# Pair-interaction tower on eight cores: paced gathers, GpSimd adds for the last field, and eight couples transposed by VectorE and ScalarE

### Which function is being tuned?

```python
e = jnp.stack([tbl_0[ids[:, 0]], ..., tbl_39[ids[:, 39]]], axis=1)      # (2048, 40, 64)
# all 780 pairs i < j of the 40 fields:
z = jnp.einsum('bie,fie,bif->bi', e[:, rowidx], param, e[:, colidx])   # param (64, 780, 64)
h = jnp.concatenate([z, dense_ctx], axis=1)                            # (2048, 796)
h = jnp.maximum(h @ W_top1 + b_top1, 0.0)                              # 512
h = jnp.maximum(h @ W_top2 + b_top2, 0.0)                              # 256
return h @ W_top3
```

### Which lines change?

Four parts. Gathers five to ten each wait until four more one-hot matrices are made, and have no spacer behind them; spacers start after the tenth. The five items of the last field join those whose halves GpSimd adds, so that their burst has 10 matmuls instead of 20. Couples 12 to 19 are no longer transposed by TensorE: VectorE transposes the staged 128x256 tile in squares of 32x32, six items ahead instead of three, and ScalarE copies the squares to their places in `pT` with 16 copies of 32 partitions x 64 columns, and then fills `p4` (and `q_last`) from `pT`. A gather that reuses a stage of such a couple would wait for its square transpose.

```diff
--- before.py
+++ after.py
@@ -39,8 +39,12 @@
 CTX_ROW = 112
 EARLY_COUPLES, EARLY_LEAD, TURN_LEAD = 6, 1, 3
 TURNED_BEHIND_BURSTS = 8
+
+SQUARED_FROM, SQUARE, SQUARE_LEAD = 12, 32, 6
 W1_FROM = 10
-WARM_UP, WARM_KEEP, SPACED_FROM, SPACER = 5, 3, 3, 200
+WARM_UP, WARM_KEEP = 5, 3
+
+PACED_FROM, ONEHOTS_EACH, SPACED_FROM, SPACER = 4, 4, 10, 200
 
 
 def pair_index(i, j):
@@ -86,7 +90,7 @@
             adds[F] = [quads[(2 * i + 1) * len(quads) // (2 * ADDS_EACH)] for i in range(ADDS_EACH)]
             a += ADD_WINDOW
     quads = [m for m in range(a, FIRST_LAST) if ITEMS[m].kind == "quad"]
-    return adds, [m for i, m in enumerate(quads) if i % 5 != 4]
+    return adds, [m for i, m in enumerate(quads) if i % 5 != 4] + list(range(FIRST_LAST, NI))
 
 
 ADDS, LATE_ADDS = plan_adds()
@@ -170,7 +174,7 @@
     for n in BURSTS[x][1]:
         if ITEMS[n].kind == "last":
             for t, (v, row) in enumerate(PLACES[n]):
-                parts[v] += [(n, v, h, t, row) for h in range(2)]
+                parts[v] += [(n, v, h, t, row) for h in range(sums_of(n))]
         else:
             v, row = PLACES[n]
             parts[v] += [(n, v, h, None, row) for h in range(sums_of(n))]
@@ -225,6 +229,7 @@
         looked_f16 = sb("looked_f16", [NL, WIDE + P * NL], F16)
         looked_tables = sb("looked_tables", [P, 2 * NL, SLICES, E])
         stage = sb("stage", [P, STAGES, BLOCKS, 2, E])
+        squares = sb("squares", [P, 2, BLOCKS, 2 * E])
         pT = sb("pT", [P, COUPLES, B])
         p4 = sb("p4", [P, QUADS, 2, B])
         q_last = sb("q_last", [E, B])
@@ -284,6 +289,7 @@
         onehot_used = sem("onehot_used")
         gathered = [sem(f"gathered{i}") for i in range(STAGES)]
         turned = sem("turned")
+        squared = sem("squared")
         p_ready = sem("p_ready")
         p4_ready = sem("p4_ready")
         q_last_ready = sem("q_last_ready")
@@ -304,9 +310,9 @@
 
         turn_before = {}
         for F in range(COUPLES):
-            lead = EARLY_LEAD if F < EARLY_COUPLES else TURN_LEAD
+            lead = EARLY_LEAD if F < EARLY_COUPLES else TURN_LEAD if F < SQUARED_FROM else SQUARE_LEAD
             n = max(FIRST_ITEM[F] - lead, 0)
-            if F >= TURNED_BEHIND_BURSTS:
+            if TURNED_BEHIND_BURSTS <= F < SQUARED_FROM:
                 behind = [b + 1 for b, _ in BURSTS if n - 2 <= b + 1 < FIRST_ITEM[F]]
                 n = min(behind, key=lambda b: abs(b - n), default=n)
             turn_before.setdefault(n, []).append(F)
@@ -364,11 +370,17 @@
             done = made = 0
             for n, F in enumerate(GATHERED_COUPLES):
                 if n >= STAGES:
-                    pool.wait_ge(turned, n - STAGES + 1)
+                    G = GATHERED_COUPLES[n - STAGES]
+                    if G < SQUARED_FROM:
+                        pool.wait_ge(turned, n - STAGES + 1)
+                    else:
+                        pool.wait_ge(squared, G - SQUARED_FROM + 1)
                 halves = [(m, t) for m in ADDS[F] for t in range(2)]
                 for y in range(2 * BLOCKS):
                     c, x = y // 2, y % 2
                     f = 2 * F + x
+                    if PACED_FROM <= done < SPACED_FROM:
+                        pool.wait_ge(onehot_made, ONEHOTS_EACH * (done - PACED_FROM + 1))
                     pool.indirect_dma_start(
                         out=stage[:, n % STAGES, c, x, :], out_offset=None, in_=tables[f][:, :],
                         in_offset=bass.IndirectOffsetOnAxis(ap=idx[:, c, ORDER[f]:ORDER[f] + 1], axis=0),
@@ -410,21 +422,40 @@
                     act.wait_ge(turned, GATHERED_COUPLES.index(F) + 1)
                 values = turned_values(F)
                 act.copy(pT[:, F, :], values).then_inc(p_ready, 1)
-                if 2 * F + 1 == LAST_FIELD:
-                    act.copy(q_last[:, :], values[E:P, :]).then_inc(q_last_ready, 1)
                 for x in range(2):
                     to = HALF * (2 * (F % 2) + x)
                     for h in range(2):
                         copied = act.copy(p4[to:to + HALF, F // 2, h, :], values[E * x + HALF * h:E * x + HALF * (h + 1), :])
                 copied.then_inc(p4_ready, 1)
 
+            def place_squares(F):
+                k = F - SQUARED_FROM
+                act.wait_ge(squared, k + 1)
+                for j in range(P // SQUARE):
+                    to = pT[SQUARE * j:SQUARE * (j + 1), F, :].rearrange("p (c i b) -> p c i b", c=BLOCKS, b=SQUARE)
+                    for i in range(P // SQUARE):
+                        copied = act.copy(to[:, :, i, :], squares[SQUARE * i:SQUARE * (i + 1), k % 2, :,
+                                                                  SQUARE * j:SQUARE * (j + 1)])
+                copied.then_inc(p_ready, 1)
+                act.wait_ge(p_ready, F + 1)
+                if 2 * F + 1 == LAST_FIELD:
+                    act.copy(q_last[:, :], pT[E:P, F, :]).then_inc(q_last_ready, 1)
+                for x in range(2):
+                    to = HALF * (2 * (F % 2) + x)
+                    for h in range(2):
+                        copied = act.copy(p4[to:to + HALF, F // 2, h, :], pT[E * x + HALF * h:E * x + HALF * (h + 1), F, :])
+                copied.then_inc(p4_ready, 1)
+
             def take_z(g):
                 act.wait_ge(reduced, 1 + CLOSING[g])
                 act.copy(zs[:, g, :], z[:, :]).then_inc(z_taken, 1)
 
             for n in range(NI):
                 for F in turn_before.get(n, ()):
-                    take_couple(F)
+                    if F < SQUARED_FROM:
+                        take_couple(F)
+                    else:
+                        place_squares(F)
                 for x in bursts_after.get(n, ()):
                     if x in CLOSING:
                         take_z(GROUPS[x])
@@ -451,6 +482,14 @@
                         dve.wait_ge(onehot_used, i - ONEHOTS + 1)
                     dve.tensor_scalar(onehot[:, i % ONEHOTS, :], looked_ids[:, n, :],
                                       row_of[:, t:t + 1], None, ALU.is_equal).then_inc(onehot_made, 1)
+
+            def square(F):
+                n, k = GATHERED_COUPLES.index(F), F - SQUARED_FROM
+                dve.wait_ge(gathered[n % STAGES], 16 * 2 * BLOCKS * (n // STAGES + 1))
+                if k >= 2:
+                    dve.wait_ge(p_ready, F - 1)
+                dve.transpose(squares[:, k % 2, :, :].rearrange("p c e -> p (c e)"),
+                              stage[:, n % STAGES, :, :, :].rearrange("p c x e -> p (c x e)")).then_inc(squared, 1)
 
             def products(n):
                 item = ITEMS[n]
@@ -478,6 +517,8 @@
                 for F in turn_before.get(n, ()):
                     if F in LOOKED_COUPLES:
                         make_onehots(F)
+                    elif F >= SQUARED_FROM:
+                        square(F)
                 if n:
                     products(n - 1)
             products(NI - 1)
@@ -578,7 +619,8 @@
                 pe.matmul(turn[:, 0:B], zeros[:, 0:P], zeros, start=True, stop=True)
             for n in range(NI):
                 for F in turn_before.get(n, ()):
-                    turn_couple(F)
+                    if F < SQUARED_FROM:
+                        turn_couple(F)
                 if n < 2:
                     pe.wait_ge(ids_ready, min(2 * n + 2, NL))
                 bilinear(n)
```

### What did one profiled run look like?

How to read it: one execution, slowest core, us unless ns; L and a number is a source line. 1 busy time by engine, 2 the same in 40 slices (tenths; PEclk the granted TensorE clock), 3 DMA queues, 4 the chain that set the end, 5 groups by cost and what they waited for, 6 DMA issues and landing times.

```text
span 194.1 us, 4069 instructions; the slowest of 8 cores (191.8 to 194.1 us)
## 1 busy us (share of the span) xinstructions
PE 187.0 (96%) x1396; PEld 113.3 (58%) x1396; DVE 135.3 (70%) x139; ACT 44.3 (23%) x118; POOL 131.5 (68%) x154
## 2 busy tenths in 40 slices
PE   6999989999998998999999999999999999999995
PEld 5554445465555646475575476556566565658682
DVE  1499598776588597677997868959888799930000
ACT  3433424533312303042003030040304000010032
POOL 3798888888984877859787866897787579000000
PEclk9999999999999999999999999999999999999999
DMA  4988713333443354545346443324132200000000
GB/s 62 271 209 199 241 22 100 109 80 118 129 128 91 101 184 169 186 135 201 104 124 224 125 122 121 129 57 151 37 111 97 102 27 2 3 0 0 0 3 0
DMA packets 9110, 20.74 MB, mean 107 GB/s; under 512 B 2305, under 2 KB 2582, under 8 KB 9090
## 3 DMA queue, kind: packets, MB, share of 16 engines
q1 hardware_dynamic: 6578, 18.19, 28.6%
q0 software_dynamic: 2048, 2.10, 6.4%
q10 hardware_dynamic: 464, 0.19, 0.4%
HBM read 20.47 MB, written 0.00 MB: 105 GB/s over the span
## 4 chain that ended last, share of the span: by engine, by line
PE 92%; DVE 4%; issue 2%; ACT 0%; DVEq 0%; ACTq 0%
PE T L529 47%; PE z L550 19%; PE turn L499 7%; DVE prod L471 3%; PE turn L562 3%; PE T L562 3%; PE turn L509 3%; PE z L499 2%; PE turn L571 2%; PE T L603 2%; PE T L547 1%; PE turn L578 1%; PE T L575 1%; PE T L609 1%; PE T L565 0%
## 5 line engine op out<-in xcount | busy, mean ns | idle before, releaser
L471 DVE TENSOR_TENSOR prod<-T,p 128x1024 f32<-128x1024 f32 x95 | 110.1, 1217 | 25.2 <-PE T L529 24.8
L529 PE MATMUL T<-pT,w 64*128 64x256 f32 x780 | 101.7, 391 | 2.4 <-DVE prod L471 1.9
L529 PEld LDWEIGHTS T<-pT,w 64*128 64x128 f32 x780 | 74.4, 186 | 27.4 <-issue 23.2
L372 POOL DMA_INDIRECT stage<-tbl,idx x64 | 61.4, 960 | 12.9 <-issue 4.4
L550 PE MATMUL z<-prod,consts_sb 128*32 128x512 f32 x300 | 37.8, 599 | 0.0
L392 POOL TENSOR_TENSOR prod<-prod 128x512 f32<-128x512 f32 x24 | 30.0, 1273 | 8.2 <-DVE prod L471 8.2
L382 POOL TENSOR_TENSOR prod<-prod 128x256 f32<-128x256 f32 x32 | 23.6, 736 | 11.4 <-DVE prod L471 10.9
L412 ACT COPY pT<-turn 128x256 f32<-128x256 f32 x17 | 6.3, 373 | 93.3 <-PE turn L509 81.3
L418 ACT COPY p<-turn 32x256 f32<-32x256 f32 x68 | 24.6, 362 | 0.8
L452 DVE TENSOR_SCALAR prod<-prod,row_of_sb 128x512 f32<-128x512 f32 x32 | 18.5, 654 | 4.3 <-ACT prod L404 4.3
L550 PEld LDWEIGHTS z<-prod,consts_sb 128*32 128x32 f32 x300 | 7.9, 109 | 17.8 <-issue 17.8
(11 more groups left out here) (40 smaller groups left out, 58.4 us busy)
## 6 DMA issues: line engine op xcount, KB each, us to landing
w<-param SPq DMA_DIRECT2D x25, 512.0 KB, 3.5
looked_tables<-tbl SPq DMA_DIRECT2D x8, 224.0 KB
w_sb<-w SPq DMA_DIRECT2D x7, 256.0 KB
stage<-tbl,idx POOLq DMA_INDIRECT x64
w<-param SPq DMA_DIRECT2D x2, 256.0 KB, 6.1
w_sb<-w SPq DMA_DIRECT2D x1, 512.0 KB
looked_tables<-tbl SPq DMA_DIRECT2D x8, 26.0 KB
w<-param SPq DMA_DIRECT2D x1, 128.0 KB, 2.0
```

The source lines that it names most:

```text
L372: pool.indirect_dma_start(out=stage[:, n % STAGES, c, x, :], out_offset=None, in_=tables[f][:, :], in_offset=bass.IndirectOffsetOnAxis(ap= ...
L471: dve.tensor_tensor(to, sums, ps, ALU.mult).then_inc(prod_ready, 1)
L529: mm = pe.matmul(T[:, ring(n) + WIDE * t + B * h:ring(n) + WIDE * t + B * (h + 1)], w[rows, n % W_ITEMS, P * h:P * (h + 1)], values, start ...
```

### How fast was the old version?

| what | value |
|---|---|
| time, median of 3 runs | 196.41 us (196.38 to 196.5) |
| the profiled execution's own time | 195.74 us |
| its span (first to last instruction, slowest core) | 194.1 us |
| TensorE (PE) matmuls busy | 187.0 us, 96% |
| VectorE (DVE) busy | 135.3 us, 70% |
| ScalarE (ACT) busy | 44.3 us, 23% |
| GpSimd (POOL) busy | 131.5 us, 68% |
| granted TensorE clock, all cores | 0.999 to 1.0 |
| chain of waits, by engine | PE 92%, DVE 4%, issue 2% |
| L372 gathers on GpSimd | 64, mean 960 ns |
| L388 spacer adds on GpSimd, 128x200 | 29, mean 551 ns |
| L392 late adds of halves on GpSimd, 128x512 | 24, mean 1273 ns |
| L418 ScalarE copies, 32x256 | 68, mean 362 ns |
| L471 VectorE products, 128x1024 | 95, mean 1217 ns (1.15 us apart in the rows of the timeline) |

### What was predicted before the run?

TensorE, busy for 96% of the span, was taken to bound the kernel. Start 2.4 + middle 3.0 - 0.8 + end 1.35 = 5.9 us, less 0.3 for gather waits, gave 190.8 us, range 189.2 to 193.2.

### Did it help?

Run time went down by 1.3%.

| | before | after |
|---|---|---|
| time, median of 9 runs | 196.41 us (196.31 to 197.04) | 194.44 us (192.38 to 202.15) |
| ratio | 1 | 0.987, 95% interval 0.984 to 0.989 |
| GpSimd gathers, mean | 960 ns | 1060 ns |
| one-hots (VectorE), mean | 654 ns | 517 ns |

The change made the kernel faster, but by a third of what was forecast, and the time lies outside the range. The runs also spread over 10 us where those of before lie within 0.7 us. The median takes all nine runs; the ratio takes the six in which neither half of the chip lay clearly behind the other, and so leaves out 195.3, 198.0 (the profiled run) and 202.2 us. The two means are of the slowest core of each profile.

The account below looks back on a forecast made before the run.

Parts of the forecast that it names:

- Gather ten is issued at about 18 us as before, so later gathers aren't delayed: In the start: without seven spacers, GpSimd would still issue gather ten at about 18 us, leaving later gathers undelayed.
- The start where nothing disturbs it: Table look-up: without seven spacers 24 one-hots run at 0.44 to 0.47 us, so TensorE's slices end 2.4 us earlier.
- The squares: Middle: TensorE saves eight couple transposes of 0.37 us, 3.0 us, less 0.8 us for products waiting behind VectorE's transposes.
- The 0.3 us set aside: Middle: 0.3 us deducted for VectorE waiting on gathers of couples 12 and 13, expected only 1 to 2 us early.
- The last burst: End: half of TensorE's last 20 matmuls (2.71 us) goes, saving 1.35 us; GpSimd's adds hide behind layer-1 matmuls.
- The other side as it was forecast: Middle: late gathers or slow squares cost about 1 us per couple, eight couples; no spacer gain, about 198 us; slower 0.06.

### Why the forecast of 190.8 us was wrong

**The main cause.** Leaving out the spacers (small adds that GpSimd makes behind its gathers) and pacing the gathers by the one-hots was forecast to gain 2.4 us and costs about 2 us instead. With that part taken back and the rest kept, the kernel took 192.5 us against 194.4 us for the whole change; added to the old kernel alone it made it 2.1% slower (200.6 us). On the core that set the time of the changed kernel's profile, GpSimd's gathers followed each other 1.2 us apart instead of 1.7 us, TensorE's signals reached VectorE and ScalarE 3.4 to 3.5 us late, TensorE had nothing to do, and its clock fell from 2.4 to 1.2 GHz: 196.3 us, against 186.8 us on the least disturbed core. With the old start, and only the spacers behind gathers 11 to 16 left out, the signals came some 7 us late on the slowest core of one die, and the kernel went from 192.5 to 205.8 us.

**A second way to the same loss.** Missing spacers are not all of it. With the pacing kept and the spacers behind gathers five to ten put back, no signal came late, but the ratio to the kernel before stayed at 0.986 (0.987 for the whole change). Two of its four runs took 192.8 us; the other two took 195.1 and 195.4 us, and the profiled one of them had a gather held up for 8 us and TensorE waiting for later ones. How the 2 us of the whole change divide between the two ways isn't shown.

**The spacers were read as a cost only.** The forecast saw that the one-hots of VectorE run 0.44 us apart before the first spacer and 0.57 us apart beside them, and took the spacers for waste. The one-hots did get faster: 24 in 9.6 us instead of 13.6. What the spacers did for the rest showed in no row of the old profile, since with them nothing was late.

**"Gather ten is issued at about 18 us as before, so later gathers aren't delayed"**: this step failed. It started at 18.1 to 18.9 us on the eight cores before and at 17.7 to 22.5 us after. On core 3 the fifth gather took 7.27 us instead of 0.94 us, until the last one-hot was made, and gather ten started at 22.2 us. A run of one-hots without a pause kept a gather waiting for the rest of its length there; with the spacers put back, one core's gather took 7.96 us, and its TensorE waited 1.3 and 2.0 us for later gathers. The Trainium skill, "SBUF — State Buffer", section "SBUF: two separate sides", states this mechanism: VectorE in a mode that uses two ports locks GpSimd out of the port pair that they share, and GpSimd can't write the descriptors of its DMAs. The gather of 7.27 us, which ended with the one-hots, agrees with it, though no run here shows the mode itself. But a one-hot takes 0.40 us, and the gather waited through some 18 of them, while gathers beside the same one-hots took 1.28 us four times in a row on core 6. What decides between the two isn't shown.

**The start where nothing disturbs it** was over-sized too: 1.4 us gained on core 6 up to the transpose of couple 11, against 2.4. The 24 slices of the look-up took TensorE 0.44 us each, with no wait for a one-hot between them, so 10.5 us in all (8.10 to 18.60 us); before, the same core had needed 12.2 us. The forecast took 12.9 us, from another core. Behind the look-up of couple 4, whose one-hots still run beside spacers, the 1.6 us had become 1.4 us.

Of this gain next to nothing reaches the time, which the slowest core sets. On some cores TensorE's clock rose from 1.2 to 2.4 GHz only at 13.8 to 14.1 us, and there the matmuls of the look-up are the limit, not the one-hots: the first product started at 23.6 us with the new start and at 23.8 us with the old one, and the spans are 191.1 and 191.4 us. So even the two runs of the changed kernel with all clocks full, 192.4 and 193.1 us, are no faster than the runs with the old start (192.3 to 193.1 us).

**The squares** were right in mechanism and size: forecast 3.0 us less 0.8 us for products held up, 2.2 us net; on core 6 the stretch from couple 11 to layer 1 got 2.3 us shorter. VectorE's transposes were under-sized (0.43 us, forecast 0.3) and ScalarE's copies nearly right (0.24 us, forecast 0.2), and both stayed inside the lead of six items. The 0.3 us set aside for VectorE waiting on the gathers of couples 12 and 13 wasn't needed on core 6, where no transpose of VectorE waited for a gather; on core 0 one waited 0.8 us.

**The last burst** was right: 1.3 us gained (forecast 1.35), with GpSimd's adds hidden behind the first matmuls of layer 1.

**The other side as it was forecast** (late gathers for the squares, or slow squares, 198 us) isn't what happened. The loss came in the first 45 us, from late signals and held-up gathers, and no path of that kind was in the forecast or its range.

**What stays open.** Why a close row of gathers goes with late signals of TensorE isn't settled. Signals were still 3.4 us late on core 3 of the changed kernel at 32 to 35 us, though its gathers had been 1.7 to 1.9 us apart again since 25 us, and on core 1 signals were late behind gathers 1.2 to 1.6 us apart. So the distance from one gather to the next isn't shown to be what counts; it may be the spacer itself, or something that piles up. It happened on cores 0 to 3 in one set of runs and on 4 to 7 in another, and in each profile it was the die whose trace also holds fewer records of signals (some 1,650 to 2,000 a core instead of 2,630 to 2,700). One die of every profile is short of records in this way, also with the kernel before and with the old start, where no signal was late. So the shortage doesn't make signals late by itself, but the two may be needed together, and the recording itself may take part. A loss of this kind can also come without the change: one of seven runs of the kernel before, with all its spacers, took 204.0 us with cores 6 and 7 at clocks of 0.983 and 0.975, while with six spacers left out all five runs of the same set were like that. The Trainium skill, "NOTIFIC — the notification-queue block", section 7.1, says that one setting of a full notification queue stalls the engine that feeds it; no run here shows whether that happened. Gathers at other distances between 1.2 and 1.7 us were not tried. It is also open why the clock rose at 10.9 and 13.9 us on cores 4 and 7 of the changed kernel's profile, against 4.7 to 6.8 us on all cores of the one before. With the old start and the rest of the change two cores rose as late (11.0 and 14.1 us), so this isn't due to the new start.

### What carries over to other kernels?

An instruction that only takes time may be there to keep two others apart; before it is left out, ask what comes closer together without it, and time that change by itself. With eight cores the slowest sets the time: a change that gains 5 us on the quietest core and makes the others uneven may gain nothing, so read the span and clock of every core, over several runs, before adding up the gains. When a change has parts that don't touch, build the one without each part: here the two quiet parts alone, the squares and the added halves, were 2 us faster than all four.

### What did the runs show that was not expected?

- A gather of GpSimd (0.94 us) took 7.2 to 8.0 us beside 24 fast one-hots of VectorE, on some cores and not on others in the same run.
- A row of gathers 1.2 us apart without spacers, against 1.7 us with them, went with signals of TensorE that came some 2 to 7 us late, on one die only, and with 13 us in the time where six spacers were left out.
- The clock fell to 1.2 GHz for 3.4 us after TensorE had waited 3.8 us on core 3 of the changed kernel, and after waits of 1.3 and 2.0 us on a core with the spacers put back; after waits of 1.1 and 1.7 us on core 2 of the changed kernel it stayed at 2.4 GHz.
- With the clock risen only at some 14 us, a core ended at 191.0 to 191.4 us with slow one-hots and with fast ones.
- One spacer add (0.55 us on GpSimd) costs VectorE about one one-hot: it made three in 1.72 us beside a gather and its spacer, and one every 0.40 us, 4.3 in 1.72 us, without spacers.
- VectorE transposed 128x256 float32 in 32x32 squares in 0.43 us, where TensorE had needed 0.37 us to transpose a couple; ScalarE moved 32x64 in 0.24 us.
